# Index copy on VectorE in two halves, gathers released by half heads, diagonal blocks by eight short operations

### What is the reference?

```python
kv_scores, indices = _pk(x, Wq_pk, pk_keys)          # 8 heads, the best 16 rows of each
ind = indices + offsets[None, None, :, None]
k = jnp.einsum('bnhk,bnhkd->bnhd', kv_scores, keys_table[ind])
v = jnp.einsum('bnhk,bnhkd->bnhd', kv_scores, values_table[ind])
sim = jnp.where(causal, jnp.einsum('bihd,bjhd->bhij', q, k), neg)
out = jnp.einsum('bhij,bjhd->bhid', jax.nn.softmax(sim, axis=-1), v)
return out @ Wo
```

### Which lines change?

GpSimd no longer copies the index. VectorE copies it in two halves of four heads each: the first half when the choice for the batch is complete and the rows of the first four heads of the batch before have landed, the second half at the end of its turn. GpSimd waits for a half before head 0 and head 4, and it waits for the ring in halves of a head, by the count that TensorE raises after each eight rows. VectorE writes its eight diagonal blocks with eight operations of 128 columns instead of one of 1024.

```diff
@@ gpsimd @@
                 if back:
-                    wait(pool, S["chosen"], b - 1)
-                    for j in range(4):
-                        wait(pool, rows_in[j], 16 * TOP * 2 * (b - 2))
-                    pool.nop(nofuse=True)
-                    pool.tensor_copy(index[:, :], index_next[:, :]).then_inc(S["index_copied"], 1)
-                    wait(pool, S["index_copied"], b - 1)
-                    pool.nop(nofuse=True)
                     for h in range(HEADS):
                         n = HEADS * (b - 2) + h
-                        wait(pool, S["rows_used"], n - 1)
-                        pool.nop(nofuse=True)
+                        if h % 4 == 0:
+                            wait(pool, S["index_copied"], 2 * (b - 2) + h // 4 + 1)
+                            pool.nop(nofuse=True)
                         for k in range(TOP):
+                            if k % HALF == 0:
+                                wait(pool, S["diag_used"], 2 * (n - 2) + k // HALF + 1)
+                                pool.nop(nofuse=True)
                             pool.indirect_dma_start(
@@ vector @@
+            def copy_index(batch, half):
+
+                for j in range(4):
+                    wait(dve, rows_in[j], 16 * TOP * (2 * batch - 1 + half))
+                cols = slice(half * 4 * TOP, (half + 1) * 4 * TOP)
+                plain()
+                dve.tensor_copy(index[:, cols], index_next[:, cols]).then_inc(S["index_copied"], 1)
@@ choose @@
                     if j == 0:
-                        wait(dve, S["index_copied"], batch)
+                        wait(dve, S["index_copied"], 2 * batch)
...
                     if j == 3:
                         dve.sem_inc(S["chosen"], 1)
+                        copy_index(batch, 0)
@@ weights_on_diagonals @@
                 wait(dve, S["diag_used"], 2 * n - 1)
-                w = mem_w[:, h * TOP:h * TOP + HALF]
-                dve.tensor_tensor(diag[:, 0, :].rearrange("p (k t) -> p k t", k=HALF),
-                                  ident[:, :].unsqueeze(1).to_broadcast([P, HALF, P]),
-                                  w.unsqueeze(2).to_broadcast([P, HALF, P]), ALU.mult).then_inc(S["diag_ready"], 1)
+                for k in range(HALF):
+                    last = dve.tensor_scalar(diag[:, 0, k * P:(k + 1) * P], ident[:, :],
+                                             mem_w[:, h * TOP + k:h * TOP + k + 1], None, ALU.mult)
+                last.then_inc(S["diag_ready"], 1)
@@ body @@
                 if has_choice:
+                    copy_index(b - 1, 1)
```

### Where does the old version spend its time?

The page is one execution under the profiler, slowest core; times in us unless marked ns, Lnnn a source line. Parts: engine busy times, 40 slices in busy tenths (PEclk is TensorE's granted clock), DMA queues, the critical chain, the costliest instruction groups (busy, mean ns, idle before and its releaser), DMA issues.

```text
span 14968.6 us, 232582 instructions
## 1 busy us (share of the span) xinstructions
PE 9545.5 (64%) x66479; PEld 8378.3 (56%) x66479; DVE 8865.5 (59%) x30656; ACT 5649.0 (38%) x15157; POOL 10474.6 (70%) x10645
## 2 busy tenths in 40 slices
PE   1456630000577777777777777777777777777775
PEld 0355530000466666666666666666666666666665
DVE  9777753332565566665666655666556666566662
ACT  0133310000244444444444444444444444444442
POOL 0377777776277777777777777777777777777777
PEclk9866655555688888888888888888888888888887
DMA  4000002221133333333333333333333333333333
GB/s 196 7 6 6 6 13 22 22 23 18 51 103 102 103 104 102 103 103 102 106 103 103 102 103 105 104 102 103 103 103 105 102 103 103 102 105 104 103 102 97
DMA packets 586586, 1256.97 MB, mean 84 GB/s; under 512 B 208263, under 2 KB 310154, under 8 KB 576524
## 3 DMA queue, kind: packets, MB, share of 16 engines
q0 software_dynamic: 468992, 1091.11, 27.0%
q1 hardware_dynamic: 106844, 139.09, 2.7%
q10 hardware_dynamic: 9648, 13.01, 0.3%
HBM read 1154.47 MB, written 88.03 MB: 83 GB/s over the span
## 4 chain that ended last, share of the span: by engine, by line
POOL 21%; PE 21%; issue 14%; DVE 13%; DMA 3%; ACT 2%; DVEq 0%; POOLq 0%; PEldq 0%; ACTq 0%
POOL ring L1417 21%; PE kT_ps L1576 6%; PE v_ps L1577 5%; DMA ring<-in_memory,index 3%; PE wide L1557 2%; PE wide L1441 1%; DVE pair_sum L1986 1%; DVE pair_sum L1982 1%; DVE found L1988 1%; PE wide L1450 1%; DVE vals_i L1947 1%; DVE z L1802 1%; PE wide L1467 1%; DVE rest L1946 1%; ACT std L1626 1%
## 5 line engine op out<-in xcount | busy, mean ns | idle before, releaser
L1417 POOL DMA_INDIRECT ring<-in_memory,index x8192 | 8100.5, 989 | 2695.7 <-issue 2470.2
L1576 PE MATMUL kT_ps<-diag,ring 128*128 128x128 f32 x16384 | 3719.4, 314 | 1115.5 <-DMA ring<-in_memory,index 1026.3
L1576 PEld LDWEIGHTS kT_ps<-diag,ring 128*128 128x128 f32 x16384 | 2996.3, 228 | 1214.2 <-issue 1054.6
L1577 PE MATMUL v_ps<-ring,diag 128*128 128x128 f32 x16384 | 3648.2, 310 | 0.0
L1577 PEld LDWEIGHTS v_ps<-ring,diag 128*128 128x128 f32 x16384 | 2967.7, 226 | 0.0
L770 POOL DMA_INDIRECT sorted_src<-moved,place x1120 | 1164.1, 1039 | 924.2 <-DVE place L682 592.0
L1752 ACT ACTIVATE diag<-ident,mem_w 128x128 f32<-128x128 f32 x4096 | 1244.5, 386 | 0.2 <-issue 0.2
L851 POOL DMA_INDIRECT rows<-node_table,index x1056 | 999.4, 946 | 341.5 <-issue 334.5
L1814 DVE SCALAR_TENSOR_TENSOR x<-wide,w_exp,x 128x128 f32<-128x128 f32 x512 | 179.2, 350 | 1695.0 <-PE wide L1433 1694.9
L913 PE MATMUL ends_ps<-ident,ends 128*32 128x128 f32 x3 | 0.8, 412 | 1408.2 <-DVEq L1029 1408.2
L913 PEld LDWEIGHTS ends_ps<-ident,ends 128*32 128x32 f32 x3 | 0.3, 122 | 1408.4 <-DVEq L1029 1408.3
(11 more groups left out here) (486 smaller groups left out, 20831.6 us busy)
## 6 DMA issues: line engine op xcount, KB each, us to landing
ring<-in_memory,index POOLq DMA_INDIRECT x8192
running<-zero_row SPq DMA_DIRECT2D x48, 1024.0 KB
routed<-in_route_wr SPq DMA_DIRECT2D x128, 257.0 KB
sorted_src<-moved,place POOLq DMA_INDIRECT x1120, 2.1
rows<-node_table,index POOLq DMA_INDIRECT x1056, 2.9
segment_first<-zero_row SPq DMA_DIRECT2D x16, 1024.0 KB
running<-state ACTq DMA_DIRECT2D x66, 192.0 KB, 2.1
adjT<-in_adjT SPq DMA_DIRECT2D x128, 64.0 KB
```

Of the source, the lines that this page charges most:

```text
L1417: pool.indirect_dma_start(out=ring[:, (h % 2) * TOP + k, :], out_offset=None, in_=io["memory"], in_offset=bass.IndirectOffsetOnAxis(ap=ind ...
L1576: pe.matmul(kT_ps[:, 0:D], row[:, 0:D], d, start=(k == 0), stop=(k == TOP - 1))
L1577: last = pe.matmul(v_ps[:, 0:D], d, row[:, D:2 * D], start=(k == 0), stop=(k == TOP - 1))
```

### How long did it take before?

| what | value |
|---|---|
| median of 3 runs (lowest to highest) | 14962.2 us (14959.59 to 14971.52) |
| time of the profiled execution, and its span | 14970.35 us, 14968.6 us |
| busy: TensorE, VectorE, ScalarE, GpSimd | 9545.5, 8865.5, 5649.0, 10474.6 us |
| gathers into the ring (L1417): count, busy, mean of one | 8192, 8100.5 us, 989 ns |
| copy of the index on GpSimd (L1409): count, mean of one | 64, 287 ns |
| first and last copy of the index | 4006.4 us, 14785.2 us |

### What was predicted before the run?

The prediction took the batch loop to be bound by GpSimd's gathers. Savings of 186, 110 and 120 us make 416 us; less 50 us for returning waits, it forecast 14,596 us, range 14,430 to 14,800 us.

### Did it help?

Change in run time: -3.4%.

The changed kernel takes 14446.49 us (median, 14436.71 to 14450.05), against 14960.9 us before in the same comparison. The ratio is 0.9656, with a 95% interval of 0.9639 to 0.9673: 514 us less.

A forecast was written before the change was run, and what follows sets the result against it.

The forecast's parts named there:

- the turn: Start of each batch on GpSimd: waiting for the last rows, the index copy and the wait behind it, 186 us to save.
- the wait for the ring: GpSimd waiting for free ring slots, 167.6 us in 191 waits; less 0.30 us each, 110 us to save.
- Bound by GpSimd, with TensorE some 15 us a batch behind it: Loop over batches: GpSimd's gathers set the pace; TensorE can follow a faster GpSimd by up to some 15 us a batch.
- the stretched gathers: GpSimd's gathers: 351 us of stretching, half put down to long diagonal operations; eight short ones were to save 120 us.
- The deduction of 50 us for waits that come back: Taken off the summed savings, for waits that come back when TensorE has less slack: 50 us.
- The forecast's way to a slower kernel: Short diagonal operations hold off a gather for up to 2.29 us instead of 1.22 us: about 15,210 us; slower 0.07.

### Why was the prediction near in the sum and wrong in the shares?

The change has three parts: the index is copied in halves by VectorE and no longer at the turn of the batch by GpSimd, the gathers wait for half heads of the ring, and eight diagonal blocks are made by short operations. The forecast was 14,596 us, 366 us less; measured were 14,446 us, 514 us less, near the fast end of the range of 14,430 to 14,800 us. By rows the sum nearly held: of the 526 us that left GpSimd's path, the turn has 186 us, the wait for the ring 105 us and the gathers' own time 188 us, against 186, 110 and 120 us forecast. What it got wrong is what each part of the change is worth.

**The main cause** is the wait for half a head. With whole heads put back alone the kernel took 14,926 us: 480 of the 514 us hang on it. At the turn TensorE multiplies no gathered rows for four of the 36 hops of a batch (12.5 us in a turn of that run's trace), and then finishes a head 24.6 us after its last gather, on average, and later heads after 15 to 22 us. A ring of two heads, freed a head at a time, leaves 20 us, 16 gathers of 1.25 us each; beyond them GpSimd stands. So of 352 us that it saved at the turn (186) and in its gathers (166) when the index copies and the short operations were in but half heads were not, 303 came back: its wait for the ring rose from 168 to 491 us, or from 110 to 413 us above the ordinary gaps. With half heads, which leave 10 us more for the second half of a head, TensorE is as late (up to 25.0 us), but the wait is 94 us in 297 waits, which is little more than the ordinary gap of 0.30 us each.

One rival isn't excluded as a share of this: TensorE's granted clock. Over the loop its mean, of stretches at 1.2 and at 2.4 GHz, was 0.89 in the changed kernel, 0.85 with whole heads put back and 0.85 before, and no run isolates it. But right behind the turn, at head 0, TensorE was about as late at either clock: 23.8 us in the changed kernel and 24.6 us with whole heads.

**Bound by GpSimd, with TensorE some 15 us a batch behind it.** The first half is right: 8192 gathers at the median with the ordinary gap are 10,210 us of the 10,942 us between the first and the last start before, and of 10,416 us now. The second half was an average that could not be used: with whole heads put back TensorE waited 680 us for gathered rows and GpSimd 491 us for TensorE, in one and the same run. In the changed kernel TensorE's wait for rows is 150 us instead of 932 us, 2.4 us a batch. Its longest wait is now for VectorE's `z`, 567 us instead of 433 us, and in the chain of work that ended last, followed back step by step to what released it, VectorE has 31% of the span instead of 13%. So a faster GpSimd would bring little more by itself; no run tried one.

**The turn, 186 us.** Right as a price once the ring is open: with GpSimd's copy put back the kernel took 190 us more. VectorE's copies didn't bind: GpSimd waited for one only ahead of the first gather of all (232 us, as long as it waited there for the choice in the kernel before). But it holds only beside the half heads, since without them the new copies and the short operations together brought 45 us.

**The wait for the ring, 110 us.** This is the step that failed. As a row it went as forecast (105 us left the path), but the forecast priced the part of the change by what the wait took in the kernel before. That wait was short only because the turn and the stretched gathers held GpSimd back already. The half heads alone, in the kernel before, brought 193 us; with the two other parts they are worth 480 us. The deduction of 50 us for waits that come back was the same question, and the half heads kept it at nothing: the ring's wait above the ordinary gaps is 5 us. That their 10 us of room suffice for TensorE's lag of up to 25.0 us was not worked out in the forecast, so this part of the good sum is luck.

**The stretched gathers, 120 us.** The mechanism was right and the size too small: the busy time of the gathers fell by 188 us. The estimate that the long operations cause half of the stretching was good: of 355 us in the kernel before, 197 us stand behind them. With the long operation put back alone the busy time rose by 138 us and the ring's wait by some 94 us, and the kernel took 238 us more. The prediction's reason, that short operations let a gather in between, is the larger part of it: with eight short products of two tensors the kernel took 176 us less than with the long one, and 72 of the 138 us stayed away. The other 62 us of time, and 66 us of busy time, come with the form, a product with one scalar per partition, which the forecast did not price. The forecast's way to a slower kernel, short operations that hold a gather for up to 2.29 us, did not come about: the longest hold by them in the changed kernel was 0.14 us. The eight together last 1.69 us in the median, within the bound of 2.29 us.

**Not in the sum.** Small gaps that the profile puts down to nothing, above 0.30 us each, fell from 89 to 42 us. They go with the half heads: 92 us with whole heads put back, 51 us with half heads alone.

The parts don't add up. Against the kernel before, half heads alone bring 193 us, half heads with VectorE's copies 287 us, half heads with the short operations 335 us, copies and short operations without half heads 45 us, all three 514 us.

### What carries over to other kernels?

A producer that fills a ring has a wait for work at its source and a wait for free slots, and a delay in one hides the other: before pricing what the removal of a delay brings, look for the place in the round where the consumer pauses, read from the trace how long after the producer the consumer then finishes a piece (24.6 us here), and compare that with the ring's room (20 us). A slack that is read as a total, such as 15 us a batch, doesn't tell this. Free the slots in pieces as small as the consumer's own count allows, which cost nothing here but a second wait: the gathers behind it start after the ordinary 0.30 us. Where GpSimd issues gathers on the critical path, prefer VectorE operations that are short and have one tensor operand.

### What did the runs show of the hardware?

A gather issued by GpSimd (0.946 us) that meets a VectorE operation on two tensors in SBUF stands until that operation ends, and finishes 0.82 us after it. In the loop of the kernel before, 769 gathers were at least 0.1 us longer than the median, by 339 us together, and every one of them ended 0.81 to 0.83 us after the end of such an operation: 362 after a diagonal operation of 1024 columns (196 us), and 407 after an operation into `pair_sum`, 512 columns each, in the search for the best rows (143 us). The page "SBUF — State Buffer" of the Trainium skill says, in its section "SBUF: two separate sides", that VectorE and GpSimd lock a shared pair of ports against each other for a whole instruction, where the VectorE operation runs in a mode with two ports, or has two inputs in SBUF and the GpSimd operation reads SBUF. The traces agree with it for the operations on two tensors (0.82 us after the end, 769 times); the gather reads its indices from SBUF.

Short products with a scalar hold a gather as well, but for less. Counted are gathers that are at least 0.02 us longer than 0.946 us and end 0.80 to 0.84 us after a diagonal operation. With the long operation put back they lose 157 us in 389 gathers (the longest hold is 1.05 us), with eight short products of two tensors 57 us in 268 (0.67 us, through several in a row), and in the changed kernel, with eight short products with a scalar, 19 us in 235 (0.14 us). The two short forms last equally long, 0.28 us in the median, so the length of one operation isn't the difference between them; what the difference is stays open, and no run shows whether the products with a scalar ran in a mode with two ports. In the changed kernel 300 gathers ran into a reduction of one tensor of 512 columns (0.69 us), and none was longer than 0.946 us by more than 0.01 us. A long product with a scalar wasn't tried.

Of the stretching that is left in the changed kernel, 142 of 162 us stand behind the operations on two tensors into `pair_sum`, which the change did not touch.
